# Gated cross-attention and quantised FFN on one core: the last 80 key columns of each tile's probabilities, packed so that 29 products take the place of 30

## The chip, the core and the metric

The kernel runs on one core of a Trainium2 chip. The metric is the device time of one execution in microseconds (us). The engines that a reader needs are TensorE (PE, matrix products; its weight loads are listed as PEld), VectorE (DVE), ScalarE (ACT), GpSimd (POOL) and SyncE (SP), which issues nearly all transfers. Each engine runs its own list of instructions in order and waits on semaphores that other engines raise.

## The reference, cut to what matters

```python
# x: (2, 1024, 256); ctx: (2, 77, 256); 16 heads of 64
q = (layernorm(layernorm(x)) @ w_q).reshape(B, SQ, 16, 64)
k, v = split(ctx @ w_kv)                       # 77 keys in each batch
attn = softmax(einsum('bqhd,bkhd->bhqk', q * 0.125, k))
x = x + tanh(g) * tanh(gate) * (einsum('bhqk,bkhd->bqhd', attn, v).reshape(...) @ w_out + b_out)
# then: layernorm, int8-like quantisation of the activations by one scale for
# the whole tensor, gate/up product, silu, quantisation, down product, residual
```

Only the attention part is touched by the change. The quantised FFN behind it needs the maximum over all of x, so it can't begin before the last attended tile is done.

## The kernel before, in words

**Tiles.** The 2048 tokens are 16 tiles of 128. Keys and heads are folded together: 16 heads times 77 keys are HK = 1232 columns, and for each batch the kernel first builds M (w_q and K multiplied out, 256 x 1232) and VW (V and w_out multiplied out, 1232 x 256). A tile then needs one wide product for its scores (18 matmuls at L1288, in three banks of 462, 385 and 385 columns), a softmax over 77 columns in each of 16 heads, and one long product of the probabilities with VW (L1302).

**Precision by halves.** Operands are fp16 pairs: a value is its fp16 rounding (hi) plus the rest (lo). The long product takes hi x hi, hi x lo and lo x hi. The 1232 key columns are JB = 10 blocks of 128; the last has 80 columns, and an 81st row holds 1.0 in the probabilities and b_out in VW (JLAST = 81). So an attended tile is 10 x 2 products with the hi half and 10 x 1 with the lo half: 30, each of 256 columns.

**The path of one tile t.** PE writes the scores; DVE takes maxima (L928) and subtracts them (L935) into Ssb; ACT takes exponentials (L738); DVE sums them (L947) and inverts (L951, rs); POOL multiplies (L581, `normalise`); ACT writes the fp16 hi half into P16 (L724, `high_half`, three instructions of 462, 385 and 385 columns); POOL writes the lo half (L589, `low_half`, three instructions); SP issues one transposing transfer for each half, P16 to PT (L489, `turned_probs`); PE attends (L1302) with PT as its weights; DVE adds the residual (L963) and takes the moments for the second layernorm (L967, L970); ACT copies and centres (L730, L731).

**What sets the order.** Each engine's program is written out by hand. PE alternates scores(t + 2) and attend(t); a Fori loop holds the pairs of tiles from 6 on. DVE's `step(i)` does the front of tile i (maxima and subtractions), the residual and moments of tile i - 3, and the sums of tile i. ACT's loop over pairs does, in this order: hi half of the odd tile i - 1, exponentials of the even tile i, centring (which waits for DVE's moments), rounding of one block of FFN weights (L793, L796), hi half of tile i, the weight block's integers (L802), exponentials of tile i + 1, centring. POOL alternates normalise and low_half. SP alternates the hi and the lo transfer of each tile and puts the transposes of weight blocks (L526) and a few presets between them. The last tile, 15, is not transposed by transfers but by PE through PSUM (L1404, L821, L1061); tiles 14 and 15 are attended by `weighted` (L1388). `awake` (L1219) is dummy matmuls between stages.

**Before the loop.** VWT, the transposed VW in halves, is filled by ACT (L691, `values`) and DVE (L1003) and turned into VW by eight transposing transfers (L483). Columns beyond 1233 are zeroed once by POOL (L608 to L611).

## Time and profile before

| | |
|---|---|
| median of 3 runs | 208.69 us (207.24 to 209.88) |
| the profiled execution's own time | 210.23 us |
| its span | 208.4 us |
| mean granted TensorE clock | 0.983 of full speed |
| products L1302 (tiles 0 to 13) | 420 |
| products L1388 (tiles 14 and 15) | 60 |
| busy: PE, DVE, POOL, ACT | 187.8, 170.4, 144.1, 127.9 us |

The page's shares of busy time are means over stages with different limits: loading and preparation (to about 50 us), attention (about 50 to 158 us), quantisation and FFN (to the end). The change lies in the second, with small pieces in the first. PE's busy time includes the dummy matmuls and pipelined overlap, so its 90% does not say by itself that PE sets the pace. What does is which wait ends last in the attention stage.

### The profile page before, as it was taken

Reading aid. Unit: us, or ns where it says so; the run is one execution under the profiler, and the core shown is the slowest. Engines: PE = TensorE matmul, PEld = TensorE weight load, DVE = VectorE, ACT = ScalarE, POOL = GpSimd, SP = SyncE. Lnnn points to the kernel's source line nnn. Section 1 sums busy time; section 2 is a strip of 40 time slices with the busy share of each in tenths; the row PEclk is TensorE's granted clock in tenths of the full one; section 3 lists DMA queues with packets and bytes.
Section 4 is the critical chain, followed back from the end, with each engine's and each line's share of the span. In section 5 each row is a group of like instructions: output and inputs, shape, how many; then the busy total and the mean of one; then the engine's idle time right before and its main releaser. Section 6 shows DMA issues by size and latency. Waiting matters only on the chain.

```text
span 208.4 us, 4374 instructions
## 1 busy us (share of the span) xinstructions
PE 187.8 (90%) x1329; PEld 131.5 (63%) x1332; DVE 170.4 (82%) x382; ACT 127.9 (61%) x262; POOL 144.1 (69%) x185
## 2 busy tenths in 40 slices
PE   4889598997799599999999999989999899998990
PEld 1858495754567367766777666756795544444880
DVE  0047998999998979897979969799968689897983
ACT  2127815939443566676696666955964689992910
POOL 4004730799899986976887768968727667585794
PEclk9999969999999879999999999999999999999999
DMA  5699990076645799987448978386556000000047
GB/s 128 225 386 363 299 291 6 3 127 127 128 83 106 145 164 215 212 198 153 97 94 209 208 145 205 71 157 126 109 119 190 0 2 0 0 3 0 0 155 251
DMA packets 68127, 28.66 MB, mean 138 GB/s; under 512 B 56177, under 2 KB 67089, under 8 KB 68113
## 3 DMA queue, kind: packets, MB, share of 16 engines
q1 hardware_dynamic: 67381, 28.48, 58.2%
q8 instruction: 8, 0.13, 0.3%
q10 hardware_dynamic: 732, 0.01, 0.2%
q14 instruction: 6, 0.05, 0.1%
HBM read 8.81 MB, written 2.10 MB: 52 GB/s over the span
## 4 chain that ended last, share of the span: by engine, by line
PE 55%; DVE 15%; DMA 10%; POOL 9%; ACT 5%; issue 4%; SPq 1%; POOLq 0%; ACTq 0%; DVEq 0%
PE bank L1302 20%; PE bank L1288 17%; DMA area<-in_L_xattn_w_q_dram 6%; PE bank L1462 5%; POOL M L675 4%; DMA PT<-area 3%; PE bank L1388 3%; PE bank L1241 3%; DVE area L1003 3%; POOL Ssb L581 2%; PE bank L1219 2%; DVE wmax L1030 2%; DVE sm L947 1%; DVE M L1014 1%; POOL area L589 1%
## 5 line engine op out<-in xcount | busy, mean ns | idle before, releaser
L1288 PE MATMUL bank<-M,xnT 128*128 (+2 forms) x288 | 52.8, 337 | 0.9 <-ACT area L691 0.7
L1302 PE MATMUL bank<-VW,PT 128*128 (+3 forms) x420 | 50.4, 279 | 2.9 <-DMA PT<-area 2.9
L581 POOL TENSOR_TENSOR Ssb<-Ssb,rs 128x385 f32<-128x385 f32 (+1 forms) x46 | 38.9, 874 | 14.8 <-DVE rs L951 14.8
L1302 PEld LDWEIGHTS bank<-VW,PT 128*128 128x128 f16 (+1 forms) x420 | 41.5, 100 | 11.4 <-issue 4.0
L589 POOL TENSOR_TENSOR area<-Ssb,area 128x385 f16<-128x385 f32 (+1 forms) x45 | 42.4, 972 | 1.3 <-ACT area L724 1.3
L1288 PEld LDWEIGHTS bank<-M,xnT 128*128 (+1 forms) x288 | 27.9, 98 | 21.7 <-ACT area L691 0.9
L724 ACT ACTIVATE area<-Ssb 128x385 f16<-128x385 f32 (+1 forms) x45 | 23.3, 543 | 14.8 <-POOL Ssb L581 14.3
L947 DVE TENSOR_REDUCE sm<-Ssb 128x5 f32<-128x385 f32 (+1 forms) x48 | 25.8, 572 | 6.1 <-ACT Ssb L738 5.7
L928 DVE TENSOR_REDUCE mx<-bank 128x5 f32<-128x385 f32 (+1 forms) x48 | 26.6, 576 | 3.5 <-PE bank L1288 3.1
L935 DVE TENSOR_TENSOR Ssb<-bank,mx 128x385 f32<-128x385 f32 (+1 forms) x48 | 26.3, 575 | 0.0
L738 ACT ACTIVATE Ssb<-Ssb 128x385 f32<-128x385 f32 (+1 forms) x48 | 22.5, 534 | 0.0
L691 ACT ACTIVATE area<-bank 128x462 f16<-128x462 f32 (+4 forms) x23 | 10.8, 532 | 18.0 <-PE bank L1241 11.2
L1462 PE MATMUL bank<-xnT,wT 128*128 128x512 bf16 x93 | 20.9, 379 | 0.7 <-ACT xnT L853 0.6
L1219 PE MATMUL bank<-ident 128*128 128x512 bf16 x67 | 16.9, 394 | 3.3 <-POOL ident_h L551 2.1
L661 POOL TENSOR_TENSOR area<-VW 128x512 f32<-128x512 f32 x12 | 15.2, 1274 | 6.3 <-ACT VW L869 6.3
L599 POOL TENSOR_SCALAR xc<-x_sb,negmean,rstd 128x256 f32<-128x256 f32 x16 | 8.7, 557 | 13.6 <-DVE rstd L898 13.5
L903 DVE BATCH_NORM_STATS2 st<-x_sb 128x6 f32<-128x256 f32 x16 | 5.6, 413 | 13.9 <-DMA x_sb<-in_x_dram 13.9
L1462 PEld LDWEIGHTS bank<-xnT,wT 128*128 128x128 bf16 x96 | 9.2, 98 | 11.1 <-issue 0.5
L1241 PE MATMUL bank<-area 128*128 128x154 f32 x64 | 12.6, 373 | 4.1 <-DVE M L1014 2.5
L730 ACT ACTIVATE mv<-mvp 128x2 f32 (+1 forms) x15 | 3.1, 204 | 20.6 <-DVE mvp L970 20.5
L863 ACT ACTIVATE VW<-bank,gus 128x512 f32<-128x512 f32 x22 | 14.5, 703 | 1.8 <-PE bank L1462 1.8
L1241 PEld LDWEIGHTS bank<-area 128*128 128x128 f32 x64 | 12.1, 256 | 4.9 <-issue 2.7
(141 smaller groups left out, 291.2 us busy)
## 6 DMA issues: line engine op xcount, KB each, us to landing
area<-blank SPq DMA_DIRECT2D x5, 512.0 KB, 3.7
x_sb<-in_x_dram SPq DMA_DIRECT2D x4, 512.0 KB, 14.8
out_dram<-M SPq DMA_DIRECT2D x6, 256.0 KB, 2.5
Ssb<-blank SPq DMA_DIRECT2D x1, 1280.0 KB, 6.2
area<-in_L_xattn_w_q_dram SPq DMA_DIRECT2D x1, 1024.0 KB, 13.0
area<-in_L_xattn_w_kv_dram SPq DMA_DIRECT2D x1, 1024.0 KB, 15.8
area<-in_L_xattn_w_out_dram SPq DMA_DIRECT2D x1, 1024.0 KB, 12.8
wdf<-in_L_ffn_w_down_dram SPq DMA_DIRECT2D x1, 704.0 KB, 5.9
```

Of the source, the lines that this page charges most:

```text
L581: pool.tensor_tensor(v, v, wide(rs, par, c), ALU.mult).then_inc(s_norm, 1)
L589: pool.tensor_tensor(P16[:, par, 1, a:z], Ssb[:, par, a:z], P16[:, par, 0, a:z], ALU.subtract)\
L724: act.activation(P16[:, par, 0, a:z], Ssb[:, par, a:z], ACT.Copy).then_inc(s_hi, 1)
L738: act.activation(part(par, c), part(par, c), ACT.Exp).then_inc(s_exp, 1)
L928: dve.tensor_reduce(mx[:, par, H0[c]:H0[c] + HB[c]], in_bank(c, base), AX.X, ALU.max).then_inc(s_max, 1)
L935: dve.tensor_tensor(heads(par, c), in_bank(c, base), top, ALU.subtract).then_inc(s_sub, 1)
L947: dve.tensor_reduce(sm[:, par, H0[c]:H0[c] + HB[c]], heads(par, c), AX.X, ALU.add).then_inc(s_sum, 1)
L1219: pe.matmul(banks[bk][:, :], ident16[:, :], ident16[:, :].unsqueeze(1).to_broadcast([P, 4, P]), start=True, stop=True)
L1241: ins = pe.matmul(bank(n)[:, (r - a) * B * KEYS:(r - a + 1) * B * KEYS], w[:, i, P * r:P * r + P], ctxT[:, i, :], start=i == 0, stop=i == ...
L1288: ins = pe.matmul(banks[base + c][:, 0:HB[c] * KEYS], xnT[:, a, kd, bass.ds(i * P, P)], rhs, start=k == 0, stop=k == 3 * KD - 1)
L1302: ins = pe.matmul(banks[6 + par][:, 0:D], PT[0:n, par, a, j, :], rhs, start=a + j + m == 0, stop=a == 1 and j == JB - 1)
L1462: ins = pe.matmul(banks[bk][:, :], wT[:, blk, w + i, :], xqT[:, i, 512 * cnk:512 * cnk + 512], start=k == 0, stop=k == KD * len(terms) - 1)
```

## The change

The last block of the hi half and the last block of the lo half are no longer two blocks of their own. Two mixed blocks take their place. Mixed block m (0 or 1) holds the tile's 80 hi columns, the 1.0, and 40 of the 80 lo columns (the first 40 in block 0, the other 40 in block 1): 121 of 128 rows in use. It is multiplied with VW's block 9 of half m, in which the 40 rows behind the bias now repeat VW's hi rows for those 40 keys. So block 0 gives hi x hi, bias, and lo x hi of 40 keys; block 1 gives hi x lo, bias rest, and lo x hi of the other 40. A tile is 9 x 3 + 2 = 29 products. Tile 15 keeps its 30.

What each engine does differently:

- ACT: the third instruction of `high_half` becomes two: a broadcast copy of 80 columns into both mixed blocks (2 x 80 columns), and 305 columns in place of 385. It waits first until the lo transfer of tile t - 2 has landed. Two small copies (`values_tail`) are added before the loop.
- POOL: the third instruction of `low_half` becomes two: 2 x 40 and 305 columns.
- SP: the hi transfer of a tile has 9 blocks in place of 10, the lo transfer 11 in place of 10 (both mixed blocks go with the lo transfer).
- PE: 18 products wait for the hi transfer alone (20 before), 11 follow the lo transfer (10 before).

ACT's list in the loop, even tile, in the kernel before (area is the room that holds P16, Ssb the softmax rows):

```order
L796 ACTIVATE w_round<-wdf,magic,dinv 128x128
L720 REGISTER_ALU
L724 ACTIVATE area<-Ssb 128x462 [waits probs_ready3,probsT_hi_of_even]
L724 ACTIVATE area<-Ssb 128x385 [waits probs_ready3] x2
L802 ISA [waits w_block_rounded]
L802 ACTIVATE area<-w_round,negmagic 128x768
L737 ISA
L738 ACTIVATE Ssb<-Ssb 128x462 [waits shifted3]
```

The same place after the change:

```order
L826 ACTIVATE w_round<-wdf,magic,dinv 128x128
L735 REGISTER_ALU
L745 ACTIVATE area<-Ssb 128x462 [waits probs_ready3,probsT_hi_of_even]
L745 ACTIVATE area<-Ssb 128x385 [waits probs_ready3]
L743 ACTIVATE area<-Ssb 128x2x80 [waits probsT_lo_of_even,probs_ready3]
L745 ACTIVATE area<-Ssb 128x305
L832 ISA [waits w_block_rounded]
L832 ACTIVATE area<-w_round,negmagic 128x768
```

One instruction with one more wait stands between the weight block's rounding and the exponentials of the odd tile; its 160 columns and the 305 take the place of 385.

PE's list at the end of the attention stage, before (tile 14's hi products, the transposes of tile 15, then the rest of tile 14 and all of tile 15):

```order
L1381 MATMUL bank<-ident,dscale 128x128 x2
L1219 MATMUL bank<-ident 128x512 x9
L1388 MATMUL bank<-VW,PT 128x256 x20
L1404 MATMUL bank<-ident,Ssb 128x128 x9
L1404 MATMUL bank<-ident,Ssb 80x128
L1388 MATMUL bank<-VW,PT 128x256 x40
```

And after:

```order
L1413 MATMUL bank<-ident,dscale 128x128 x2
L1249 MATMUL bank<-ident 128x512 x9
L1426 MATMUL bank<-VW,PT 128x256 x18
L1442 MATMUL bank<-ident,Ssb 128x128 x9
L1442 MATMUL bank<-ident,Ssb 80x128
L1426 MATMUL bank<-VW,PT 128x256 x41
```

Two products leave the front of the transposes and one comes in behind them.

The diff, cut to its core:

```diff
+    JT = JB - 1
+    TAIL = HK - JT * P
+    TAIL_2 = TAIL // 2
...
-        PT = sb("PT", [P, 2, 2, JB, P], fp16)
+        PT = sb("PT", [P, 2, 2 * JB, P], fp16)
...
+        mixed = P16[:, :, 2 * JT * P:2 * JB * P].rearrange("p a (m n) -> p a m n", m=2)
...
             def turned_probs(t, a):
                 par = t % 2
-                room = P16[:, par, a, :]
-                sp.dma_start_transpose(out=PT[:, par, a, :, :], in_=room).then_inc(s_pt[a][par], 16)
+                lo, hi = (0, JT) if a == 0 else (JT, 2 * JB)
+                sp.dma_start_transpose(out=PT[:, par, lo:hi, :], in_=P16[:, par, P * lo:P * hi]).then_inc(s_pt[a][par], 16)
...
             for i in range(KD):
                 sp.wait_ge(s_vthi, len(MJ) * (i + 1))
+                sp.wait_ge(s_vtail, i + 1)
                 turned_values(0, i, 0)
...
 # POOL, low_half
-                    pool.tensor_tensor(P16[:, par, 1, a:z], Ssb[:, par, a:z], P16[:, par, 0, a:z], ALU.subtract)\
-                        .then_inc(s_lo, 1)
+                    if z > JT * P:
+                        z = JT * P
+                        tail = Ssb[:, par, z:HK].rearrange("p (m k) -> p m k", m=2)
+                        pool.tensor_tensor(mixed[:, par, :, TAIL + 1:TAIL + 1 + TAIL_2], tail,
+                                           mixed[:, par, 0, 0:TAIL].rearrange("p (m k) -> p m k", m=2), ALU.subtract)
+                    pool.tensor_tensor(P16[:, par, JT * P + a:JT * P + z], Ssb[:, par, a:z], P16[:, par, a:z],
+                                       ALU.subtract).then_inc(s_lo, 1)
...
 # ACT, high_half
-                    act.activation(P16[:, par, 0, a:z], Ssb[:, par, a:z], ACT.Copy).then_inc(s_hi, 1)
+                    if z > JT * P:
+                        if half is not None:
+                            act.wait_ge(s_pt[1][par], half * 16)
+                        z = JT * P
+                        act.activation(mixed[:, par, :, 0:TAIL],
+                                       Ssb[:, par, z:HK].unsqueeze(1).to_broadcast([P, 2, TAIL]), ACT.Copy)
+                    act.activation(P16[:, par, a:z], Ssb[:, par, a:z], ACT.Copy).then_inc(s_hi, 1)
...
+            def values_tail(i):
+                act.wait_ge(s_vthi, len(MJ) * (i + 1))
+                act.activation(VWT[:, :, i, :, HK + 1:HK + 1 + TAIL_2],
+                               VWT[:, :, i, 0, JT * P:HK].rearrange("p b (m k) -> p b m k", m=2), ACT.Copy)\
+                    .then_inc(s_vtail, 1)
...
 # PE, attend
-                    for j in range(JB):
-                        n = P if j < JB - 1 else JLAST
+                    for j in range(JT):
                         for m in range(2 - a):
...
+                for m in range(2):
+                    rhs = VW[:, bass.ds(bt, 1), JT, m, :].rearrange("p b n -> p (b n)")
+                    ins = pe.matmul(banks[6 + par][:, 0:D], PT[:, par, 2 * JT + m, :], rhs, start=False, stop=m == 1)
```

## Rows read from the trace of the kernel before

**Rows 1.** The page: busy time by engine, and TensorE's granted clock in 40 slices.

```profile
PE 187.8 (90%) x1329; PEld 131.5 (63%) x1332; DVE 170.4 (82%) x382; ACT 127.9 (61%) x262; POOL 144.1 (69%) x185
PEclk9999969999999879999999999999999999999999
```

**Rows 2.** Who waited for whom, 70 to 160 us: total us, times, longest us.

```profile
POOL Ssb L581 <- DVE rs L951: 14.3, 13, 1.8
...
PE bank L1302 <- DMA PT<-area: 2.9, 2, 2.2
```

**Rows 3.** The chain that ended last, in time: start us, us, what.

```profile
67.52 3.39 DMA PT<-area
...
71.05 5.10 PE bank L1302 x30
76.15 3.14 PE bank L1288 x18
...
134.11 3.67 DMA PT<-area
...
137.97 3.81 PE bank L1302 x30
...
144.91 3.28 PE bank L1302 x30
...
150.58 2.19 PE bank L1388 x20
```

**Rows 4.** Stretches from tile 6's first maximum to 8's, from 12's to 14's.

```profile
84.26:97.62 13.36, 13.36 (x102) 9.69 (x100) 11.93 (x28) 9.36 (x21) 10.38 (x13) 1.00 0.87 185
...
124.34:137.69 13.35, 12.91 (x96) 8.89 (x93) 11.74 (x28) 9.41 (x22) 10.69 (x13) 1.00 0.72 152
```

**Rows 5.** Timeline of ACT in a pair: start, us, instruction, count, [idle before <-releaser].

```profile
129.92 0.20 ACT L730 ACTIVATE mv<-mvp 128x2 f32 x1 [1.61 <-DVE mvp L970]
...
131.43 0.87 ACT L796 ACTIVATE w_round<-wdf,magic,dinv 128x128 f32 x2
132.20 1.40 ACT L724 ACTIVATE area<-Ssb 128x462 f16<-128x462 f32 x3
133.51 0.92 ACT L802 ACTIVATE area<-w_round,negmagic 128x768 f32 x1
134.33 1.41 ACT L738 ACTIVATE Ssb<-Ssb 128x462 f32<-128x462 f32 x3
```

**Rows 6.** Timeline of DVE, same columns: tile 13's sums, tile 14's front.

```profile
135.01 0.63 DVE L947 TENSOR_REDUCE sm<-Ssb 128x6 f32<-128x462 f32 x1 [1.35 <-ACT Ssb L738]
...
137.69 1.10 DVE L928 TENSOR_REDUCE mx<-bank 128x6 f32<-128x462 f32 x2 [0.22 <-issue]
```

**Rows 7.** ACT's and POOL's groups by form, whole span: busy us, mean ns.

```profile
L724 ACT ACTIVATE area<-Ssb 128x385 f16<-128x385 f32 x30 | 15.2, 522 | 4.2 <-POOL Ssb L581 3.7
...
L724 ACT ACTIVATE area<-Ssb 128x462 f16<-128x462 f32 x15 | 8.8, 584 | 10.6 <-POOL Ssb L581 10.6
...
L589 POOL TENSOR_TENSOR area<-Ssb,area 128x385 f16<-128x385 f32 x30 | 27.0, 924 | 0.0
...
L589 POOL TENSOR_TENSOR area<-Ssb,area 128x462 f16<-128x462 f32 x15 | 16.0, 1067 | 1.3 <-ACT area L724 1.3
```

**Rows 8.** Single microseconds: length, PE, PEld, DVE, ACT, POOL busy, clock, DMA, GB/s.

```profile
71.00:72.00 1.00, 0.95 (x8) 0.84 (x9) 1.00 (x3) 0.82 (x3) 1.00 (x2) 0.84 1.12 215
72.00:73.00 1.00, 1.00 (x7) 0.69 (x6) 1.00 (x3) 0.74 (x3) 1.00 (x2) 0.50 1.08 204
...
75.00:76.00 1.00, 1.00 (x11) 0.85 (x10) 1.00 (x5) 0.09 (x1) 0.20 (x1) 0.95 3.09 135
```

**Rows 9.** Timeline of DVE: tile 5's front waits for its scores.

```profile
77.36 0.64 DVE L928 TENSOR_REDUCE mx<-bank 128x6 f32<-128x462 f32 x1 [1.05 <-PE bank L1288]
```

**Rows 10.** Timeline of ACT before the loop: the last four hi halves of VWT.

```profile
45.96 1.64 ACT L691 ACTIVATE area<-bank 128x462 f16<-128x462 f32 x4 [3.21 <-PE bank L1253]
```

**Rows 11.** Timeline of SP: the issue of tile 14's hi transfer.

```profile
146.59 1.25 SPq L489 DMA_TRANSPOSE PT<-area  x1
```

More of the change, by code:

```diff
@@ L70, in flamingo_gated_cross_attention_then_quantised_ffn @@
     assert FR * 2 == P and JLAST <= P
+    JT = JB - 1
+    TAIL = HK - JT * P
+    TAIL_2 = TAIL // 2
+    assert TAIL % 2 == 0 and TAIL + 1 + TAIL_2 <= P
     ctx = ExitStack()
@@ L165, in flamingo_gated_cross_attention_then_quantised_ffn @@
         P16_AT = KD * B * JB * P
-        P16 = area[:, P16_AT:P16_AT + 2 * JB * P].bitcast(fp16).rearrange("p (a m n) -> p a m n", a=2, m=2)
+        P16 = area[:, P16_AT:P16_AT + 2 * JB * P].bitcast(fp16).rearrange("p (a n) -> p a n", a=2)
+        mixed = P16[:, :, 2 * JT * P:2 * JB * P].rearrange("p a (m n) -> p a m n", m=2)
         assert P16_AT + 2 * JB * P <= 3 * KD * INNER + PAIRS * D
@@ L220, in flamingo_gated_cross_attention_then_quantised_ffn @@
         s_vthi = sem("vwT_hi_ready")
+        s_vtail = sem("vwT_tail_copied")
         s_vw = [sem(f"vw_of_batch{b}") for b in range(B)]
@@ L442, in turned_place @@
         def turned_place(a, j, n, w):
-            return PT[0:w, 1, a, j:j + n, :]
+            at = a * JT + j if j < JT else 2 * JT + a
+            return PT[0:w, 1, at:at + n, :]
         def turned_count(q):
@@ L607, in _ @@
             pool.wait_ge(s_job, J_V + len(KJ))
-            pool.memset(VWT[:, :, :, :, HK + 1:JB * P], 0.0).then_inc(s_pads, 1)
-            pool.memset(P16[:, :, :, HK:JB * P], 0.0).then_inc(s_pads, 1)
+            pool.memset(VWT[:, :, :, :, HK + 1 + TAIL_2:JB * P], 0.0).then_inc(s_pads, 1)
+            pool.memset(mixed[:, :, :, TAIL:P], 0.0).then_inc(s_pads, 1)
             pool.wait_ge(s_pads, 2)
-            pool.memset(P16[:, :, 0, HK:HK + 1], 1.0).then_inc(s_pads, 1)
+            pool.memset(mixed[:, :, :, TAIL:TAIL + 1], 1.0).then_inc(s_pads, 1)
             normalised(2)
@@ L776, in _ @@
             exps(0, 0)
-            values(range(4, 12))
+            values(range(4, 6))
+            values_tail(0)
+            values(range(6, 12))
+            values_tail(1)
             high_half(0, 0)
@@ L1297, in attend @@
                     pe.wait_ge(s_pt[a][par], half * 16 + 16)
-                    for j in range(JB):
-                        n = P if j < JB - 1 else JLAST
+                    for j in range(JT):
                         for m in range(2 - a):
-                            rhs = VW[0:n, bass.ds(bt, 1), j, m, :].rearrange("p b n -> p (b n)")
-                            ins = pe.matmul(banks[6 + par][:, 0:D], PT[0:n, par, a, j, :], rhs, start=a + j + m == 0,
-                                            stop=a == 1 and j == JB - 1)
+                            rhs = VW[:, bass.ds(bt, 1), j, m, :].rearrange("p b n -> p (b n)")
+                            pe.matmul(banks[6 + par][:, 0:D], PT[:, par, a * JT + j, :], rhs, start=a + j + m == 0,
+                                      stop=False)
+                for m in range(2):
+                    rhs = VW[:, bass.ds(bt, 1), JT, m, :].rearrange("p b n -> p (b n)")
+                    ins = pe.matmul(banks[6 + par][:, 0:D], PT[:, par, 2 * JT + m, :], rhs, start=False, stop=m == 1)
                 ins.then_inc(s_pv, 1)
@@ L1385, in weighted @@
                 for j in js:
-                    n = P if j < JB - 1 else JLAST
-                    for m in range(2 - a):
-                        ins = pe.matmul(banks[6 + par][:, 0:D], PT[0:n, par, a, j, :], VW[0:n, B - 1, j, m, :],
-                                        start=start and j + m == 0, stop=stop and j == JB - 1)
+                    if j < JT:
+                        terms = [(P, a * JT + j, m) for m in range(2 - a)]
+                    elif t < TILES - 1:
+                        terms = [(P, 2 * JT + m, m) for m in range(2)] if a == 1 else []
+                    else:
+                        terms = [(JLAST, 2 * JT, m) for m in range(2)] if a == 0 else [(TAIL, 2 * JT + 1, 0)]
+                    for n, at, m in terms:
+                        ins = pe.matmul(banks[6 + par][:, 0:D], PT[0:n, par, at, :], VW[0:n, B - 1, j, m, :],
+                                        start=start and j + m == 0, stop=stop and j == JT and m == terms[-1][2])
                 return ins
```

## The prediction, on record before the changed kernel ran

> **What bounds the kernel now.** I read the page first, then the waits of the attention stage, then the chain in order of time, then that stage cut into stretches of two tiles, and last the timelines of ACT and DVE inside one pair.
>
> The page shows PE busy for 90% of the span, and its clock below full speed in a few slices only [rows 1]. That invites the reading that one product less in each tile is time won one for one. The waits seem to agree: between 70 and 160 us PE waited for the turned probabilities only twice, 2.9 us in all, while POOL waited 13 times for DVE's inverse sums [rows 2]. The chain is mostly PE: attend and scores back to back, 3.28 us and 3.14 us, so 6.42 us for a tile and 12.84 us for a pair [rows 3]. One product is 3.28 / 30 = 0.109 us.
>
> The stretches say something else. From the first maximum of tile 6 to that of tile 8 it is 13.36 us, and from tile 12's to tile 14's 13.35 us [rows 4]. The softmax line needs 13.35 us for a pair where PE's own work is 12.84 us. PE starts with a stock of work and loses 0.51 us of lead in every pair, until at 137.25 us (134.11 plus 3.14 us of scores) it stands before tile 12 and waits for a transfer that lands at 137.78 [rows 3]. So PE is on the chain only because it starts late; the softmax line is what has the longer period.
>
> Why 13.35? On ACT, the moments arrive at 129.92; centring, weight rounding, the hi half (132.20), the integers (133.51) and the exponentials (134.33) follow without a gap [rows 5]. DVE had been idle 1.35 us for those exponentials when it began tile 13's sums at 135.01, and at 137.69 it begins the next pair with only 0.22 us of loop overhead before it [rows 6]. From 124.34 to 129.9 the same ring is DVE work. Each instruction of this ring lengthens every pair. The even tile's hi half lies in it: the instruction list puts it between rounding and integers.
>
> **The change, part by part.**
>
> *Products.* 15 tiles (0 to 14) lose one of 0.109 us, 1.64 us in all. It counts only where PE isn't waiting.
>
> *ACT's hi half.* One more instruction and 80 more columns. L724 takes 522 ns for 385 columns and 584 ns for 462 [rows 7]: 0.81 ns a column, and 0.21 us that don't depend on the width. Three in a row take 1.40 us [rows 5] where their means add up to 1.63, so each join hides 0.11 us. The added cost is 0.21 + 80 x 0.00081 - 0.11 = 0.17 us. Lower bound 0.08 (a join that hides more), upper bound 0.37: two 128-column instructions of L796 take 0.87 us [rows 5], 0.43 each, less the 0.06 for the 80 columns that the other one loses. I take 0.17, since the new one is the same Copy from Ssb as L724, without scales from memory. In an odd tile ACT waits for POOL anyway and the exponentials after it have a few tenths of slack; there it is free. In an even tile it lengthens the ring: the period becomes 13.52 us. The added wait, for the lo transfer of tile t - 2, looks at something issued some 10 us earlier: free.
>
> *POOL's lo half.* Same elements, one more instruction. L589: 924 and 1067 ns for 385 and 462 columns [rows 7], 1.86 ns a column, so 0.21 us fixed. Bounds 0.1 and 0.3. POOL idles 14.3 us in 13 waits for DVE [rows 2], over 1 us for each tile, and this covers it in the loop. Without that cover it would be 0.42 us a pair.
>
> *Transfers.* Hi 9 blocks, lo 11, from 3.39 us to landing for 10 [rows 3]. I take 0.1 us less and 0.1 us more, bounds 0 and 0.34 (proportional). Lo lands well before its products in steady state. Free.
>
> *Before the loop.* Tile 1's lo half puts 0.21 us on POOL ahead of tile 2's normalising, and tile 2's hi half 0.17 on ACT, so tile 2's hi transfer lands 0.3 us later than 70.91. But attend(2) takes 5.10 us for 3.28 us of work [rows 3], because the clock stands at half speed from about 71.8 to 75.1 us [rows 8]: the start 0.3 us later is paid in the stretch where the products are slow and one fewer is needed, so its end stays within 0.1 us. DVE waits 1.05 us there for PE's scores of tile 5 [rows 9], which swallows what ACT and POOL add. Attend(3) then gives 0.11 us back. Tile 6's front: 0.1 us earlier (bounds -0.2, +0.5, the latter if that half-speed stretch is absent in a run). The two copies of values_tail lie in and just behind a pause of 3.21 us of ACT [rows 10]: the first is free; the second delays ACT's next work by some 0.3 us, which POOL's own load hides before it reaches a bound. Upper bound 0.3.
>
> *The sum against the profiled execution.* Tiles 6, 8, 10 and 12 each put 0.17 us between tile 6's front and tile 14's: +0.68, minus 0.1: tile 14's front +0.58. Its own hi half +0.17, its transfer -0.1: the issue at 146.59 [rows 11] becomes 147.34, it lands at about 150.65, and with 0.18 us from landing to product (as at 137.78 to 137.97) PE begins at 150.83, where it began at 150.58 [rows 3]: +0.25. Of the products around the last transposes two leave and one comes: -0.11. The end of attention moves by +0.14 us; the FFN behind it is untouched. Of the 1.64 us of products, 0.11 is left; the rest turns into waits of PE. For the profiled execution that is 210.23 + 0.14 = 210.4 us. That execution lies 1.5 us above the median, and in it tile 12's hi transfer was issued 0.5 us after ACT had finished (133.60 to 134.11, [rows 3, 5]), which held PE back by itself. Where this delay is absent, PE begins tile 14 about 0.4 us earlier before the change and gains nothing after it. So I take the middle of 0.14 and 0.54, 0.3 us, on the median: **209.0 us**.
>
> **The rivals.**
>
> *A. PE is the bound after all.* If the ring has slack that I don't see (the 0.17 us vanishes because ACT overlaps it), and the waits at tile 12 are an accident, all 15 products count: 208.7 - 1.6 = 207.1. For it: most of the chain is PE, with two waits [rows 2, 3]. Against: two stretches 40 us apart have the same 13.35 us at a PE load of 12.84, and the last one has PE idle 0.44 us [rows 4]. Between this and the forecast lie cases where the 0.17 is 0.08: 208.5. Chance 0.18.
>
> *B. The clock falls in the loop.* PE now has 12.62 us of work in 13.52, so it idles 0.9 us a pair from about tile 10 on. After the idle time before 71.05, 2.2 us, the clock went to half speed (1.2 GHz for 2.4) for some 3.3 us, and attend(2) took 1.8 us longer [rows 2, 3, 8]. After the 0.7 us before 137.97 it did not. If one such stretch falls on tiles 10 to 15, PE becomes late by 1.8 less 0.6 to 0.9 of what it would have waited, near the end, where nothing takes it back: 209.0 + 1.2 to 1.8 = 210.2 to 210.8; two of them 212. [...] Chance 0.15.
>
> The Trainium skill (TensorE: Matmul & The Clock Gate, A second HAM failure mode: psum-queue depth-cycling) says that frequent short idles between groups of products can make the clock alternate between its two levels. By that rule this change invites the trouble, and the time would be rival B's; the trace so far has one short idle without a fall, which is why it gets no more than 0.15.
>
> *C. ACT's new instruction costs its upper bound*, 0.37: five of them (tiles 6 to 14, even) 0.2 us dearer each, 210.0. If the exponentials of even tiles lose their slack too, 211. Chance 0.12.
>
> The forecast, 208.4 to 209.9, has 0.55.
>
> **The numbers.** The runs shown spread by 1.3% among themselves, so 2% (4.2 us) is about what a measurement of this kernel can tell from no change. Faster by over 2% would need 204.5 us, more than twice all removed products: 0.01. Slower by over 2%, 212.9, would need rivals B and C together: 0.03. Within: 0.96. The range takes in A and B with one stretch: 207.3 to 210.9; outside lie the lower edge of A, two falls of the clock, and a spread of the runs beyond that.
>
> **What would show it.** Right: in stretches of two tiles from tile 8 on, DVE's period is 13.5 us in place of 13.35, and PE waits for the turned probabilities in more tiles (10, 12, 14) for 0.5 to 0.9 us, with 406 products in tiles 0 to 13; the new ACT instruction lasts 0.33 us; POOL's waits for DVE shrink by about 0.4 us a pair. Wrong: a period below 13.35 (then A), a granted clock of 0.5 between 100 and 150 us (B), a period of 13.7 or more or DVE waiting for even tiles' exponentials (C). A half-speed stretch that moves or vanishes near 72 us would shift the start by up to 0.6 us either way.

## The result, and the profile after

| | before | changed |
|---|---|---|
| median of the runs made side by side, us | 209.28 (207.24 to 210.01, 4 runs) | 210.87 (210.52 to 211.66, 4 runs) |
| ratio | 1 | 1.013 [1.008, 1.018] |
| profiled execution: time / span, us | 210.23 / 208.4 | 211.66 / 209.9 |
| mean granted clock of TensorE | 0.983 | 0.980 |
| PE busy, us / instructions | 187.8 / 1329 | 188.2 / 1314 |
| ACT busy, us / instructions | 127.9 / 262 | 130.9 / 279 |

The changed kernel is slower, by 1.3% as the ratio has it. The forecast was 209.0 us, 0.3 above the earlier median of 208.69; 1.013 times that median is 211.4, above the upper end of the range, 210.9. A second set of runs, told as an experiment below, gave a ratio of 1.011. That is less than the 2% named in the prediction, but both intervals lie above 1. The ratios are formed from the fast executions alone, because some executions of each kernel are slower whatever the kernel is; the medians as they stand give 1.008, and 1.009 in the second set.

The page of the changed kernel, busy time and granted clock in 40 slices, answers to [rows 1]:

```profile
PE 188.2 (90%) x1314; PEld 129.5 (62%) x1317; DVE 170.3 (81%) x382; ACT 130.9 (62%) x279; POOL 145.6 (69%) x200
PEclk9999969999999889999999999999999999999998
```

Fifteen matmuls are gone and PE is busy as long as before (188.2 for 187.8 us): busy time did not sink with the number of products here. ACT has 17 instructions and 3.0 us more. From 84 to 159 us no slice shows a lower clock.

Stretches of two tiles, from tile 6's first maximum to 8's, from 8's to 10's and from 12's to 14's, with the columns of [rows 4]:

```profile
84.62:98.57 13.95, 13.95 (x104) 10.02 (x103) 11.94 (x28) 9.84 (x23) 10.63 (x15) 1.00 0.89 180
98.57:112.09 13.52, 13.52 (x103) 9.81 (x102) 11.75 (x28) 9.72 (x24) 10.96 (x15) 1.00 0.58 112
...
125.60:139.12 13.52, 13.24 (x96) 8.95 (x95) 11.75 (x28) 9.72 (x24) 10.96 (x15) 1.00 0.71 151
```

In steady state a pair takes 13.52 us where it took 13.35. The first stretch takes 13.95 where it took 13.36, and that is another matter than the period.

The timeline of ACT in one pair, with the columns of [rows 5], and DVE's next instruction:

```profile
132.70 0.86 ACT L826 ACTIVATE w_round<-wdf,magic,dinv 128x128 f32 x2
133.47 0.99 ACT L745 ACTIVATE area<-Ssb 128x462 f16<-128x462 f32 x2
134.36 0.32 ACT L743 ACTIVATE area<-Ssb 128x160 f16<-128x160 f32 x1
134.59 0.44 ACT L745 ACTIVATE area<-Ssb 128x305 f16<-128x305 f32 x1
134.93 0.92 ACT L832 ACTIVATE area<-w_round,negmagic 128x768 f32 x1
135.76 1.40 ACT L759 ACTIVATE Ssb<-Ssb 128x462 f32<-128x462 f32 x3
...
136.44 0.63 DVE L977 TENSOR_REDUCE sm<-Ssb 128x6 f32<-128x462 f32 x1 [1.51 <-ACT Ssb L759]
```

The hi half is now four instructions. From its first to the integers it is 1.46 us (133.47 to 134.93) where it was 1.31, and DVE waits 1.51 us for the exponentials where it waited 1.35.

The waits of the attention stage, 70 to 160 us, with the columns of [rows 2]:

```profile
POOL Ssb L591 <- DVE rs L981: 13.9, 13, 1.6
DVE sm L977 <- ACT Ssb L759: 6.1, 6, 1.5
...
PE bank L1331 <- DMA PT<-area: 3.1, 5, 2.0
```

PE waits for the turned probabilities five times, not twice, but for 3.1 us in all where it was 2.9.

The span grew by 1.44 us (208.43 to 209.87 to the last instruction's end). Where that lies, by marks that both traces have (a front is DVE's first maximum of a tile):

| stretch | before | changed | difference |
|---|---|---|---|
| start to tile 4's first maximum | 70.33 | 70.77 | +0.44 |
| tile 4's to tile 8's | 27.29 | 27.80 | +0.51 |
| tile 8's to tile 14's | 40.07 | 40.55 | +0.48 |
| tile 14's to the last residual | 20.58 | 20.13 | -0.45 |
| last residual to the end of the span | 50.16 | 50.62 | +0.46 |

### The profile page after: what moved, and what is told of

Read it like the earlier page. It is cut to its first block, busy times and chain, and to the rows that moved or that the text cites. A ratio compares the mean times of both kernels' runs of the same rounds, so it can differ in the third digit from the quotient of the medians.

```text
span 209.9 us, 4391 instructions
## 1 busy us (share of the span) xinstructions
PE 188.2 (90%) x1314; PEld 129.5 (62%) x1317; DVE 170.3 (81%) x382; ACT 130.9 (62%) x279; POOL 145.6 (69%) x200
## 4 chain that ended last, share of the span: by engine, by line
POOL 33%; PE 20%; issue 16%; DVE 15%; DMA 8%; ACT 5%; POOLq 1%; SPq 1%; ACTq 0%; DVEq 0%
POOL Ssb L591 13%; POOL area L604 13%; DMA area<-in_L_xattn_w_q_dram 6%; PE bank L1500 5%; POOL M L690 4%; PE bank L1426 3%; PE bank L1271 3%; DVE area L1033 3%; PE bank L1249 2%; POOL area L602 2%; DMA PT<-area 2%; PE bank L1318 2%; DVE wmax L1060 2%; DVE sm L977 1%; DVE M L1044 1%
## 5 line engine op out<-in xcount | busy, mean ns | idle before, releaser
L1331 PE MATMUL bank<-VW,PT 128*128 (+1 forms) x378 | 46.6, 280 | 3.7 <-DMA PT<-area 3.5
L591 POOL TENSOR_TENSOR Ssb<-Ssb,rs 128x385 f32<-128x385 f32 (+1 forms) x46 | 38.9, 872 | 14.3 <-DVE rs L981 14.3
L1331 PEld LDWEIGHTS bank<-VW,PT 128*128 128x128 f16 x378 | 36.8, 100 | 13.6 <-issue 4.7
L604 POOL TENSOR_TENSOR area<-Ssb,area 128x462 f16<-128x462 f32 (+2 forms) x45 | 40.7, 919 | 1.4 <-ACT area L745 1.4
L745 ACT ACTIVATE area<-Ssb 128x462 f16<-128x462 f32 (+2 forms) x45 | 22.6, 514 | 12.2 <-POOL Ssb L591 11.8
```

What stands on the lines that cost most here:

```text
L591: pool.tensor_tensor(v, v, wide(rs, par, c), ALU.mult).then_inc(s_norm, 1)
L604: pool.tensor_tensor(P16[:, par, JT * P + a:JT * P + z], Ssb[:, par, a:z], P16[:, par, a:z], ALU.subtract).then_inc(s_lo, 1)
L745: act.activation(P16[:, par, a:z], Ssb[:, par, a:z], ACT.Copy).then_inc(s_hi, 1)
L1331: pe.matmul(banks[6 + par][:, 0:D], PT[:, par, a * JT + j, :], rhs, start=a + j + m == 0, stop=False)
```

## Experiments

Each kernel starts from the kernel before or from the changed one, as its first words say. Medians and intervals are of several rounds beside the kernel before on the same chip; the kernel before had 209.6, 209.4 and 209.9 us in the three sets, the first for the change in four pieces, the second for the changed kernel again, VW early and each kernel with its integers late, the third for the rest.

### The change in four pieces

**One product less, nothing else** (from before; block 9 of the lo half is left out in tiles 0 to 14, so that a small part of the sum is missing):

```diff
-                    for j in range(JB):
+                    for j in range(JB - a):
...
-            weighted(TILES - 2, 0, 1, range(JB), False, True).then_inc(s_pv, 1)
+            weighted(TILES - 2, 0, 1, range(JB - 1), False, True).then_inc(s_pv, 1)
```

> The kernel before with one product less in each of tiles 0 to 14 and nothing else changed (the product of the last lo block with VW's hi block is left out, so that small part of the sum is missing). Theory 1 (the ring of ACT and DVE has the longer period, 13.35 us a pair): the period stays 13.35 us, PE waits longer for the turned probabilities from tile 11 on, the end of attention moves by -0.1 to -0.6 us of 1.64. Theory 2 (PE and the transfers of the lo half are what is late): the full 1.6 us appears, the period becomes 12.6 to 12.9 us, and the change lost it again in its lo path.

Measured: 209.9 us, ratio 1.000 [0.997, 1.003]. The stretch from tile 8 to 10:

```profile
97.57:110.93 13.36, 13.36 (x101) 9.67 (x100) 11.74 (x29) 9.40 (x22) 10.68 (x13) 1.00 0.59 113
```

Without the products the period (from the front of one even tile to the next one's) stays 13.36 us. PE is no bound, and the 1.64 us of removed products are worth nothing in the loop. From tile 4's front to the last residual it is 87.48 us for 87.94, 0.46 less. All but 0.03 of it lies behind tile 14's front (20.15 us for 20.58), about as much as the changed kernel gets back there.

**ACT's hi half in four instructions, nothing else** (from before, with the 80 more columns and the wait for the lo transfer):

```diff
+                    if z > 9 * P:
+                        if half is not None:
+                            act.wait_ge(s_pt[1][par], half * 16)
+                        z = 9 * P
+                        act.activation(P16[:, par, :, z:HK],
+                                       Ssb[:, par, z:HK].unsqueeze(1).to_broadcast([P, 2, HK - z]), ACT.Copy)
                     act.activation(P16[:, par, 0, a:z], Ssb[:, par, a:z], ACT.Copy).then_inc(s_hi, 1)
```

> The kernel before, in which only ACT's third instruction of the hi half is split as in the change (a broadcast copy of 80 columns to two places, then 305 columns, and the added wait); 30 products, 10 and 10 blocks. Theory 1: the period of a pair goes from 13.35 to 13.52 us, tile 14's front comes 0.7 us later from the four pairs plus 0.2 to 0.5 us from the start, the whole +0.7 to +1.3 us. Theory 2: nothing, 0 +- 0.3 us.

Measured: 210.8 us, ratio 1.004 [1.000, 1.007], at the lower end of what was expected by the ratio. Tiles 8 to 10:

```profile
97.08:110.61 13.53, 13.46 (x99) 9.27 (x97) 11.75 (x29) 9.73 (x24) 10.69 (x13) 1.00 0.58 112
```

This one edit gives the changed kernel's period, 13.50 to 13.53 us in every pair from tile 6 on, with all 30 products in place. The 0.2 to 0.5 us expected from the start did not show between tile 4 and tile 8 (27.32 us for 27.29).

**POOL's lo half in four instructions, nothing else** (from before):

```diff
+                    if z > 9 * P:
+                        z = 9 * P
+                        lo2, s2, hi2 = [v.rearrange("p (m k) -> p m k", m=2)
+                                        for v in (P16[:, par, 1, z:HK], Ssb[:, par, z:HK], P16[:, par, 0, z:HK])]
+                        pool.tensor_tensor(lo2, s2, hi2, ALU.subtract)
```

> The kernel before, in which only POOL's third instruction of the lo half is split as in the change (2 x 40 and 305 columns), 0.19 us more a tile. Theory 1: the period stays at 13.35 us; the start is later by about 0.2 us, since tile 1's lo half delays tile 2 and with it the transfers of tiles 2 and 3; the whole +0.1 to +0.4 us. Theory 2: the lo transfers are later in every tile and PE waits for them, +0.6 to +1.2 us.

Measured: 210.1 us, ratio 1.003 [0.999, 1.008]. Tiles 8 to 10:

```profile
97.30:110.66 13.36, 13.36 (x101) 9.70 (x100) 11.76 (x28) 9.40 (x22) 10.97 (x15) 1.00 0.59 113
```

POOL is busy 0.3 us more in the pair and the period doesn't move: in the loop it is covered. Ahead of the loop it isn't. From tile 2's front to tile 4's it is 15.21 us, against 15.00 to 15.07 in the kernels with POOL's lo half whole (but for ACT's split alone, 15.94, where PE was late for tile 3 and the marks can't be compared). In the kernels that carry the change it is 15.29 to 15.32.

**Transfers of 9 and 11 blocks, products grouped 18 and 12, nothing else** (from before):

```diff
-                room = P16[:, par, a, :]
-                sp.dma_start_transpose(out=PT[:, par, a, :, :], in_=room).then_inc(s_pt[a][par], 16)
+                room = P16[:, par, :, :].rearrange("p a n -> p (a n)")
+                lo, hi = (0, JB - 1) if a == 0 else (JB - 1, 2 * JB)
+                sp.dma_start_transpose(out=PT_room[:, par, lo:hi, :], in_=room[:, P * lo:P * hi]).then_inc(s_pt[a][par], 16)
...
```

> The kernel before, in which the hi transfer of a tile has 9 blocks and the lo transfer 11, and PE takes the last hi block's two products after the lo transfer (18 and 12 in place of 20 and 10); 30 products, ACT and POOL as before but for the added wait. Theory 1: -0.1 to +0.3 us, the period stays at 13.35. Theory 2: PE waits for the lo transfer in late tiles, +0.5 to +1 us.

Measured: 209.9 us, ratio 1.000 [0.996, 1.004], period 13.35 us. The transfers alone cost nothing, and neither does ACT's added wait for the lo transfer, which this kernel has too.

**The changed kernel once more**, unedited, to see which of its features are steady:

> The changed kernel again, with more runs. From the single parts: the ring costs 0.17 us in each of four pairs (+0.7 us), the start +0.5 us (the issue of tile 3's hi transfer behind two of VW's transposes), the end of attention gives back 0.4 us of products, the FFN adds 0 to 0.5 us. Theory 1: +0.8 to +1.4 us against the kernel before. Theory 2 (something that only the sum of the parts does, such as the lo path): +2 us or more, as the first ratio of 1.013 would have it.

Measured: 211.3 us, ratio 1.011 [1.005, 1.018], period 13.52 to 13.54 us. Tile 4 to tile 8 takes 27.57 us, so of the +0.51 in the first table +0.28 is there again. The stretch behind the last residual is 50.69 us, again half a microsecond longer than before.

The ratio is 2.4 us and the medians differ by 1.8, both more than the 0.8 to 1.4 that was expected from the parts; the traces hold 1.4. The rest lies in which executions are compared. Of the 86 executions of the kernel before in the three sets, 18 have a mean granted clock of 0.995 or more and a median of 208.4 us, and the other 68 a median of 209.9. All ten executions of the changed kernel (four in the first table, six here) have 0.980 to 0.992, with a median of 211.2: 1.3 us more than the executions of the kernel before that are like them. That the change itself keeps the clock down is not shown: with VW early or the last weights early, told next, three executions of ten of the changed kernel have a clock of 1.0.

### What the start and the end cost

Between the probabilities of tiles 1 to 3, SP issues the four transposes of the other batch's VW: one behind tile 1's, two behind tile 2's, one behind tile 3's. SP in the changed kernel, then PE and DVE (columns as in [rows 5]):

```profile
71.53 3.19 SPq L492 DMA_TRANSPOSE VW<-area  x2
74.81 3.99 SPq L498 DMA_TRANSPOSE PT<-area  x2
...
79.71 3.11 PE L1331 MATMUL bank<-VW,PT 128*128 128x256 f16 x27 [0.28 <-DMA PT<-area]
83.25 1.99 PE L1318 MATMUL bank<-M,xnT 128*128 x10 [0.21 <-issue]
...
84.62 0.64 DVE L958 TENSOR_REDUCE mx<-bank 128x6 f32<-128x462 f32 x1 [0.57 <-PE bank L1318]
85.60 0.56 DVE L958 TENSOR_REDUCE mx<-bank 128x5 f32<-128x385 f32 x1 [0.34 <-PE bank L1318]
```

And PE in the kernel before:

```profile
79.12 3.44 PE L1302 MATMUL bank<-VW,PT 128*128 128x256 f16 x30
82.45 2.80 PE L1288 MATMUL bank<-M,xnT 128*128 x15
```

Tile 3's hi transfer is issued at 74.81, behind two pieces of VW; before it was 74.26. It lands 4.7 us after its issue in the kernel before, at about 78.95, and PE came for it at 79.12 without a wait: 0.2 us of margin. In the changed kernel it lands 4.8 us after its issue, PE waits for it and starts attend(3) at 79.71, so that scores(6) start 0.8 us late (83.25 for 82.45) and DVE waits for them twice; the first wait was there before too (0.53), the second was not. **One piece of VW moved from behind tile 2's to behind tile 1's probabilities** (from the changed kernel):

```diff
-                for k in {1: [0], 2: [1, 2], 3: [3]}.get(t, []):
+                for k in {1: [0, 1], 2: [2], 3: [3]}.get(t, []):
```

> The changed kernel with the second of VW's four late transposes issued behind tile 1's transfers, not behind tile 2's, so that tile 3's hi transfer has one fewer ahead of it on SP. Theory 1 (that queue makes attend(3) late): tile 3's hi transfer is issued 1 us or more earlier, PE waits less before attend(3), tile 8's front comes 0.3 to 0.8 us earlier counted from tile 4's front, and the whole is 0.3 to 0.8 us faster than the changed kernel. Theory 2 (the start is late by POOL and ACT alone): no difference.

Measured: 209.8 us, ratio 1.006 [1.002, 1.009]. SP and PE:

```profile
70.16 1.70 SPq L492 DMA_TRANSPOSE VW<-area  x1
72.28 3.54 SPq L498 DMA_TRANSPOSE PT<-area  x2
...
76.72 3.11 PE L1331 MATMUL bank<-VW,PT 128*128 128x256 f16 x27
```

PE no longer waits there, and tile 4 to tile 8 takes 27.34 us for 27.80 and 27.57. (By the medians this version is 1.5 us faster than the changed kernel in the same set. The trace does not bear that out as an effect of the edit: tile 2's front, ahead of it, already lies 1.0 us earlier, at 54.11 for 55.12.) The same edit in **the kernel before** is the control:

> The kernel before with VW's second late transpose issued behind tile 1's transfers. Theory 1 (the queue on SP bounds the start in the kernel before too, where TensorE's clock does not fall): 0 to -0.7 us, with tile 3's hi transfer issued as soon as ACT has written it. Theory 2: nothing.

Measured: 208.8 us, ratio 0.997 [0.992, 1.001], tile 4 to 8 27.02 us for 27.29. So the order is worth about 0.3 us there too: the queue's order is a fault of both kernels. With VW early the changed kernel takes 0.16 us more than the kernel before in each of the two pairs from tile 4 to tile 8 (13.82 and 13.52 us for 13.66 and 13.36), which is the price of ACT's split. What the queue adds to the difference between the two kernels is therefore 0.2 us at most in the first trace and nothing in the second.

At the end, the last block of weights is turned only behind the landing of tile 14's lo transfer (a wait in SP's list), and POOL sums the turned weights after that. SP, POOL and DVE in the changed kernel:

```profile
153.84 1.21 SPq L536 DMA_TRANSPOSE wT<-area  x1
...
159.01 2.15 POOL L657 TENSOR_TENSOR wd_sum<-wd_sum,wT 128x256 f16<-128x256 f16 x3
...
160.53 0.79 DVE L1121 TENSOR_SCALAR xc<-x_sb,mv 128x256 f32<-128x256 f32 x1
```

And in the kernel before:

```profile
152.14 1.21 SPq L526 DMA_TRANSPOSE wT<-area  x1
...
156.66 2.16 POOL L642 TENSOR_TENSOR wd_sum<-wd_sum,wT 128x256 f16<-128x256 f16 x3
...
159.56 0.35 DVE L1091 TENSOR_SCALAR xc<-x_sb,mv 128x256 f32<-128x256 f32 x1
```

The transpose is issued 1.7 us later and POOL's three sums start 2.35 us later, so that they now run beside DVE's centring of tile 15, which is on the path. It takes 0.79 us where it took 0.35. The experiment takes **the wait out of SP's list** (from the changed kernel), so that the last weights go first:

```diff
-                if t == TILES - 2:
-
-                    sp.wait_ge(s_pt[1][par], 16 * TILES // 2)
```

> The changed kernel without SP's wait for tile 14's lo transfer ahead of the last weight block's transpose. From the traces of the changed kernel: that transpose goes out 1.7 us later than before, POOL's sums over the weights come later, and DVE's centring of tile 15 takes 0.79 us in place of 0.35 beside them. Theory 1 (the two engines share something): the transpose goes out about 1.5 us earlier, the centring falls back to 0.35 us, the stretch from the last residual to the end loses 0.3 to 0.5 us. Theory 2 (the longer end has another cause): that stretch stays at 50.6 us.

Measured: 209.8 us, ratio 1.003 [0.998, 1.007]:

```profile
150.61 1.23 SPq L533 DMA_TRANSPOSE wT<-area  x1
...
158.98 0.35 DVE L1118 TENSOR_SCALAR xc<-x_sb,mv 128x256 f32<-128x256 f32 x1
```

The transpose goes out 3.2 us earlier, 1.7 of it counted from the last residual. The centring is back at 0.35 us and the stretch behind the last residual at 50.1 us.

The rows tell more than that the two run side by side. POOL's third sum ends at 161.16 (159.01 plus 2.15) and the centring that began at 160.53 ends at 161.32, just behind it. In the run with the product left out, POOL and DVE:

```profile
158.82 0.66 POOL L644 TENSOR_TENSOR wd_sum<-wd_sum,wT 64x256 f16<-64x256 f16 x1
...
158.96 0.55 DVE L980 TENSOR_SCALAR var_e<-mv 128x16 f32<-128x16 f32 x1
```

This small instruction of 128x16 takes 0.17 us in the kernel before. Here it begins inside POOL's sum and ends at 159.51, 0.03 behind the sum's end at 159.48. With the transfers alone it took 0.34 us and ended 0.03 behind the same sum, with POOL's split 0.24 us, again 0.03 behind. So in these traces DVE's tensor_scalar that starts inside a POOL instruction is over only when POOL's running instruction is, while DVE's batch-norm statistics (0.43 us) and maximum (0.42 us) keep their time beside the same sums. This covers the 0.46 us: the centring +0.44, and an instruction at 162.18 beside POOL's next copy, 0.26 us for 0.17. It also gives the up to 0.38 us by which that stretch differs between the kernels that have a centring of 0.34 us: with the product left out the small instruction takes 0.38 us more and the stretch is 50.48 us. The other way round, POOL's copy, 0.39 us with ACT's split, takes 0.53 in the kernel before, where the centring began ahead of it. The Trainium skill (SBUF — State Buffer, Terms) says that DVE and GpSimd share a port pair which one holds for its full instruction while the other is blocked. The trace agrees, with DVE as the one blocked, by up to 0.45 us.

### The order in the ring

The ring holds another instruction that nobody in it needs: the 0.92 us of weight integers stand ahead of the odd tile's exponentials. **In the kernel before they go behind them:**

```diff
                 high_half(i, 0, pair)
-                weight_integers(f)
                 exps(i + 1, 1)
+                weight_integers(f)
```

> The kernel before with ACT's integers of the weight block (0.92 us) moved behind the odd tile's exponentials, out of the ring. Theory 1: the ring falls from 13.35 to about 12.4 us, PE's 12.84 us becomes the bound, DVE no longer waits 1.35 us for the exponentials, PE no longer waits at tile 12; -0.8 to -1.4 us. Theory 2: the period does not change with ACT's order, 0 +- 0.3 us.

Measured: 207.7 us, ratio 0.994 [0.989, 0.999]. Tiles 8 to 10:

```profile
95.26:108.10 12.84, 12.84 (x98) 9.38 (x97) 12.03 (x29) 9.40 (x22) 10.68 (x13) 1.00 0.62 118
```

The period falls by 0.51 us to 12.84, which is PE's own work as the prediction had it from [rows 3]. **The same edit in the changed kernel:**

> The changed kernel with the same move of ACT's integers. Theory 1: with the ring shorter than PE's own 12.62 us, the products that were removed now count; the period is 12.6 to 12.7 us, and the whole is 1.5 to 2.5 us faster than the kernel before, 0.7 to 1.3 us faster than the kernel before with the same move. Theory 2: the lo path keeps PE waiting, no faster than the kernel before with the move.

Measured: 208.1 us, ratio 0.997 [0.992, 1.001], period 12.68 to 12.70 us. In the period, the products that the change removes do show, by 0.15 us a pair. In the whole they don't: 1.5 to 2.5 us below the kernel before were expected and 0.7 to 1.3 below the partner with the same move, and the interval takes in 1 while the median is 0.4 us above the partner's. In the traces the change gains 0.74 us from tile 4's front to the last residual (85.65 for 86.39), and loses 0.29 from tile 2's to tile 4's and 0.22 at the end.

### Both kernels with the three orders put right

Each kernel with VW early, the last weights early and the integers late. **The change with all three:**

> The changed kernel with all three orders altered: integers behind the exponentials, VW's second late transpose earlier, no wait ahead of the last weight block's transpose. Theory 1: start, ring and end no longer eat what the products give; from tile 4's front to the last residual 85.2 us or less (the changed kernel 88.3 to 88.5, before 87.9), the end 50.1 to 50.2 us; 2.5 to 3.5 us faster than the kernel before. Theory 2 (the change costs something that no order cures): no faster than the kernel before with the same three orders.

Measured: 206.8 us (206.0 to 207.3), ratio 0.989 [0.984, 0.994]. Tiles 8 to 10:

```profile
96.09:108.78 12.69, 12.69 (x97) 9.28 (x95) 11.74 (x29) 9.72 (x24) 10.96 (x15) 1.00 0.62 119
...
121.47:134.16 12.69, 12.16 (x93) 8.78 (x91) 11.75 (x29) 9.72 (x24) 10.96 (x15) 1.00 0.79 161
```

The 12.69 us is no longer PE's own work: PE's step is 6.30 to 6.32 us a tile, 12.6 a pair, and in the last of these rows it idles 0.53 us. Something else has the longer period again; what it is, no run here shows.

**The kernel before with all three:**

> The kernel before with the same three orders altered, as the partner of the run before: what the packed blocks are worth once PE is the bound. Theory 1: 1 to 1.5 us slower than it from tile 4's front on, less 0.2 to 0.3 us of start that POOL and ACT save; 1.5 to 2.3 us faster than the kernel before. Theory 2: equal to its partner or faster.

Measured: 207.8 us (205.6 to 208.7), ratio 0.992 [0.987, 0.996]. Tiles 10 to 12 (the pair ahead of it takes 13.02 us):

```profile
109.21:122.04 12.83, 12.83 (x98) 9.37 (x97) 12.03 (x28) 9.39 (x22) 10.69 (x13) 1.00 0.88 199
```

In these two traces the packed blocks save 1.4 us from tile 4's front to the last residual (84.63 for 86.03) and cost 0.3 from tile 2's to tile 4's; the medians differ by 1.05 us. The two intervals overlap over most of their length, so it is the traces, one of each kernel, that carry this difference. The change with all three orders has the lowest median of the versions run here, 1.1% ahead of the kernel before; against its partner the times alone don't decide.

All marks side by side, us (fronts are DVE's first maximum of a tile; "centring" is the DVE instruction on tile 15):

| kernel | tile 4 to 8 | later pairs | tile 4 to last residual | from there to the end | centring |
|---|---|---|---|---|---|
| before | 27.29 | 13.35 to 13.37 | 87.94 | 50.16 | 0.35 |
| changed | 27.80 | 13.51 to 13.52 | 88.48 | 50.62 | 0.79 |
| changed, again | 27.57 | 13.52 to 13.54 | 88.29 | 50.69 | 0.80 |
| before, a product less | 27.28 | 13.34 to 13.36 | 87.48 | 50.48 | 0.34 |
| before, ACT's split | 27.32 | 13.50 to 13.53 | 88.49 | 50.27 | 0.53 |
| before, POOL's split | 27.33 | 13.35 to 13.36 | 88.00 | 50.22 | 0.34 |
| before, transfers 9 and 11 | 27.36 | 13.35 | 87.90 | 50.31 | 0.34 |
| changed, VW early | 27.34 | 13.51 to 13.52 | 88.04 | 50.61 | 0.77 |
| changed, last weights early | 27.66 | 13.50 to 13.52 | 88.32 | 50.12 | 0.35 |
| changed, integers late | 26.73 | 12.68 to 12.70 | 85.65 | 50.32 | 0.57 |
| before, integers late | 26.35 | 12.83 to 12.84 | 86.39 | 50.10 | 0.35 |
| before, VW early | 27.02 | 13.35 to 13.36 | 87.66 | 50.13 | 0.35 |
| changed, all three | 25.69 | 12.68 to 12.69 | 84.63 | 50.11 | 0.34 |
| before, all three | 25.81 | 12.83 to 13.02 | 86.03 | 50.10 | 0.35 |

## Why the prediction was wrong: right ring, wrong ends

**Where the difference lies.** For the profiled execution the forecast was +0.14 us and the two traces differ by 1.44. The end of attention came 0.84 us later than forecast, all of it by tile 8's front, and the FFN took 0.46 us more where nothing was forecast. The medians and ratios say 1.6 to 2.7 us; what they have beyond the traces goes with the granted clocks, as told under the second set of runs.

**What bounds the kernel: right.** The ring between ACT and DVE sets the period and PE does not; leaving out the products alone changed nothing in it, and taking 0.92 us of ACT's work out of the ring shortened it.

**ACT's price: right.** 0.17 us was predicted for each pair and 0.15 to 0.18 measured, alone and in the whole change. The groups by form, with the columns of [rows 7]:

```profile
L743 ACT ACTIVATE area<-Ssb 128x160 f16<-128x160 f32 x15 | 5.0, 330 | 2.4 <-POOL Ssb L591 2.4
...
L745 ACT ACTIVATE area<-Ssb 128x305 f16<-128x305 f32 x15 | 6.6, 441 | 0.0
...
L602 POOL TENSOR_TENSOR area<-Ssb,area 128x80 f16<-128x80 f32 x15 | 5.1, 341 | 0.0
...
L604 POOL TENSOR_TENSOR area<-Ssb,area 128x305 f16<-128x305 f32 x15 | 11.6, 770 | 0.0
```

The new Copy takes 0.330 us, as forecast from the slope of two widths. POOL's two pieces take 1.11 us for 0.924, +0.19 where +0.21 was said, but its waits for DVE shrink by 0.4 us in all 13 (13.9 for 14.3), where the forecast had 0.4 for each pair. The transfers land 3.2 us (9 blocks) and 3.5 us (11) after their issue where it was 3.4: -0.2 and +0.1 for the -0.1 and +0.1 that were taken.

**"Before the loop": the step that failed.** It had tile 6's front 0.1 us earlier, and with the ring's 0.17 tile 8's 0.07 later. Tile 6's came 0.36 later and tile 8's 0.95. The first half of the step held: tile 4's front was 0.44 us late, attend(2) began 0.26 us late, and the half-speed stretch [rows 8] and DVE's wait for tile 5's scores, 0.77 us for 1.05 [rows 9], took up most of it, so that tile 5's front was 0.15 us late (77.51 for 77.36). What failed is "Attend(3) then gives 0.11 us back". The forecast followed tile 2's hi transfer and not tile 3's, which queues behind two VW pieces on SP, and it never looked at that queue. In the kernel before that transfer was just in time, by 0.2 us. In the changed kernel it was issued 0.55 us later and attend(3) began 0.59 us later, which no slack took up any more. The bound of +0.5 given for that step holds tile 6's front but not tile 8's.

How the 0.88 us at tile 8's front divides is only partly settled. The 0.29 us from tile 2's front to tile 4's is in every kernel that carries the change, and POOL's split alone gives about 0.2 of it. The 0.15 us ahead of tile 2's front can't be told from chance: that front lies anywhere between 53.3 and 55.5 us in the traces. From tile 4 to tile 8 the ring's price falls on two pairs and not on one, as the two kernels with VW early show (0.16 us each), and the first trace has up to 0.2 us more from the queue. None of the four pieces alone shows any of the +0.51 (27.28 to 27.36). Which of them must come together for it I did not run.

**"The end of attention moves by +0.14": too small by 0.84.** This follows from the start. The end of the chain of waits:

```profile
144.18 3.47 DMA PT<-area
...
147.69 1.16 PE bank L1331 x9
...
151.51 2.13 PE bank L1426 x18
...
154.73 4.50 PE bank L1426 x41
...
159.25 0.50 DVE x_sb L993
```

Tile 14's front came 0.85 us later than forecast (139.12 for 138.27), and its hi transfer, put at 147.34, was issued at 148.17; PE begins tile 14 at 151.51 where 150.83 was forecast. Start and ring account for that. The chain also shows what the prediction denied: the transfer ahead of PE's group at 147.69 is a lo transfer of 11 blocks, 3.47 us long. "Lo lands well before its products" is wrong for tiles 9 and 13: at 120.75 and 147.69 PE had waited 0.29 and 0.20 us for it. From tile 14's front to the last residual the forecast gives -0.44 us (+0.14 for +0.58) and -0.45 was measured. The sum is right there, but not by its own terms: PE begins tile 14 with 0.50 us less behind the front, not 0.33, and what follows takes 0.05 us more, not 0.11 less.

**"The FFN behind it is untouched": the second that failed.** It is 0.46 and 0.53 us longer in the two profiled executions of the changed kernel. The delay of tile 14's lo transfer reaches POOL's sums of the weights, and those take 0.44 us from DVE's centring. Wherever the centring stayed at 0.35 us, that stretch was 50.1 to 50.5 us, and with SP's wait taken out it was 50.12. The step failed because it took the FFN's start from DVE and PE alone, and POOL's sums and SP's wait ahead of them were in no row.

**PE's waits: more in number, but short.** Forecast were 0.5 to 0.9 us at tiles 10, 12 and 14. Past 90 us PE waited only three times for the turned probabilities, 0.2 to 0.3 us each, at tiles 9, 11 and 13. It had started the loop late and had work to catch up: it ran 103 matmuls in the pair from 98.57 us where a pair holds 94 (two times 18 and 29), and 96 in the last one.

**The rivals.** A, PE as the bound, is refuted by the run with a product less. B, a fall of the clock in the loop, did not happen: the granted clock is 1.00 in the loop's stretches of every kernel whose row stands above, though PE idled 0.28 us in the changed kernel's last pair. (The price of B does not follow from its own sum: 1.8 less 0.6 to 0.9 is 0.9 to 1.2 us, so 209.9 to 210.2, where 210.2 to 210.8 stands.) C, ACT's instruction at its upper bound, is refuted by 0.330 us. What the forecast missed came from none of the three, but from two places that it had put at zero or below.

**Half speed near 72 us.** The prediction said that it could move or vanish. It is there in both first traces and in the second of the changed kernel, and in none of the other eleven, some of which have stretches at half speed near 27 or 50 us. The idle time alone does not tell: PE had been idle 2.05 us before attend(2) in the changed kernel, and the granted clock fell to 0.50; with VW early it had been idle 2.06 us at the same place and the clock stayed at 1.00. Tile 4's front lies anywhere between 68.3 and 70.8 us, so single medians of 0.3% teach little here; the stretches between marks do.

## What to carry to other kernels

Before taking work off an engine, compare its own work for one round with the round's length. If the round is longer (13.35 us for 12.84), look for the ring that sets it and ask which of its instructions nobody in the ring needs; moving 0.92 us of integers one line down was worth more than 15 products, and made part of the products count in the period. For each transfer that a change delays, read which transposes stand ahead of it in the queue that issues it and how much margin it has where it lands (0.2 us here), and at the program's end who works beside whom: a delay of a microsecond can put two engines in each other's way.

## What the runs showed of the hardware that was not expected

- A DVE fp32 tensor_scalar that begins inside an instruction of POOL (in one trace 0.03 us ahead of it) ends just behind it, by 0.03 us (128x16) or some 0.15 us (128x256): 0.77 to 0.80 us for 0.35 (128x256) beside the three sums, 0.53 to 0.57 beside POOL's next copy, and 0.24, 0.34 and 0.55 us for 0.17 (128x16). What it costs depends on where in POOL's instruction it begins. DVE's tensor_reduce and batch-norm statistics beside the same sums keep their 0.42 and 0.43 us.
- ACT's short Copy instructions are dear by count: 0.330 us for 160 columns and 0.441 for 305, so 0.21 us that don't depend on the width, of which a join with the next one hides about 0.1.
- One product less shortens PE's step by 0.10 to 0.12 us where PE runs without a wait: from one attend's start to the next it is 6.30 to 6.32 us (6.32 from 109.52 to 115.84) with 29 and 6.42 (110.79 to 117.21) with 30, in the two kernels with all three orders.
